# A layer of recurrent mixing with experts: start loads reordered, five late sums moved from TensorE to VectorE, new instruction orders

## What was changed

The identity (the first 128 columns of the constants) is loaded ahead of the other constants, with a semaphore of its own; the weights are issued by SyncE between the loads of `x`, in order of use, and the two matrices of the channel layer after the last `x`. GpSimd writes the token numbers after four of its `first` steps. For chunks 11 to 15 TensorE now only computes the shared expert's product in the bank, and VectorE adds the routed rows from SBUF to the bank and writes the sum to SBUF, where ScalarE takes its silu. A wait of `make_s` on the previous chunk is added. The hand-written orders of TensorE, ScalarE, GpSimd and VectorE are new from end to end; below are the start and the end of them.

```diff
 EARLY = 11
 ADDED = 13
 SUMS = list(range(CHUNKS))
-ON_VECTOR = (0, 1, 2, 3, 4, 5, 6, 7, 8, 9, 10)
 def program(nc, x, vecs, cst, att_w, f_kw, f_vw, gate_w, sh_up, sh_dn, ex_w, out):
...
-        s_w = sem("vectors_constants_router_loaded")
+        s_w, s_wc = sem("vectors_identity_loaded"), sem("constants_router_loaded")
...
             return s_kk, n + 1
         def summed(p):
-            before = sum(1 for m in SUMS[:p] if m in ON_VECTOR)
-            return (s_fd, before + 1) if SUMS[p] in ON_VECTOR else (s_fy, p - before + 1)
+            return s_fd, p + 1
         def transposed(eng, t):
...
                     sp.wait_ge(s_xn, c - 3)
                 sp.dma_start(tiles(XI[c % 4][:, :]), rows(x, c)).then_inc(s_xi[c % 4], 16)
-            for c in range(4):
-                load_x(c)
+            load_x(0)
+            load_x(1)
+            sp.dma_start(SUP[:, :], sh_up).then_inc(s_wu, 16)
+            sp.dma_start(ATT[:, :], att_w).then_inc(s_wa, 16)
+            load_x(2)
+            load_x(3)
+            sp.dma_start(CST[:, P:NCST], cst[:, P:NCST]).then_inc(s_wc, 16)
+            sp.dma_start(SDN[:, :], sh_dn).then_inc(s_wd, 16)
             sp.wait_ge(s_pad, 2)
             sp.dma_start(xs_dram[EXPERTS * REGION:XROWS, :].rearrange("(n p) c -> p n c", p=P),
                          PAD[:, :].unsqueeze(1).to_broadcast([P, SPARE, XROW])).then_inc(s_fill, 16)
...
+            sp.dma_start(FKW[:, :], f_kw).then_inc(s_wf, 16)
+            sp.dma_start(FVW[:, :], f_vw).then_inc(s_wf, 16)
             sp.dma_start(out[0:ADDED * CHUNK // 2, :], x[0:ADDED * CHUNK // 2, :]).then_inc(s_pre, 16)
             sp.dma_start(out[ADDED * CHUNK // 2:ADDED * CHUNK, :], x[ADDED * CHUNK // 2:ADDED * CHUNK, :]).then_inc(s_pre, 16)
             sp.wait_ge(s_map, 1)
...
                 if q == 0:
+                    pe.wait_ge(s_xt, m + 1)
                     if m > 1:
                         pe.wait_ge(s_sh, m - 1)
-                    elif m == 0:
-                        pe.wait_ge(s_xt, 1)
...
             def final_sum(m):
-                p = SUMS.index(m)
-                pe.wait_ge(s_fr_in[p % 4], 16 * (p // 4 + 1))
-                if any(n not in ON_VECTOR for n in SUMS[:p]):
-                    pe.wait_ge(s_fw, p)
-                else:
+                if m == EARLY:
                     pe.wait_ge(s_hx, XTILES)
                     pe.wait_ge(s_xh, XTILES + 4)
+                else:
+                    pe.wait_ge(*summed(SUMS.index(m - 1)))
                 b = RING[2]
-                nc.tensor.matmul(b[:, :], ident, RR[p % 4], start=True, stop=False)
-                if m < EARLY:
-                    nc.tensor.matmul(b[:, :], ident, part(XT, m, CHUNK), start=False, stop=True).then_inc(s_fy, 1)
-                    return
                 pe.wait_ge(s_hs, 2 * m + 2)
                 h = HS[m % 2]
                 for j in range(TPC):
                     for q in range(EQ):
                         last = nc.tensor.matmul(part(b, j, CH), h[:, q * CHUNK + j * P:q * CHUNK + (j + 1) * P],
-                                                part(SDN, q, CH), start=False, stop=(j + q == TPC + EQ - 2))
+                                                part(SDN, q, CH), start=(q == 0), stop=(q == EQ - 1))
                 last.then_inc(s_fy, 1)
...
-            pe.wait_ge(s_w, 16 * 3)
+            pe.wait_ge(s_w, 16 * 2)
             first_transpose(0)
             z1_transpose(0)
             pe.wait_ge(s_wu, 16)
             shared_part(0, 0)
+            pe.wait_ge(s_wc, 16 * 2)
             logits(0)
...
             final_sum(11)
             late_part(13, 0)
+            final_sum(12)
+            z2_transpose(14)
+            late_part(13, 1)
             ffn_value(13, 2)
             ffn_value(13, 3)
-            late_part(13, 1)
-            final_sum(12)
-            z2_transpose(14)
-            late_part(14, 0)
-            final_sum(13)
             ffn_receptance(14)
             ffn_key(14, 0)
-            late_part(14, 1)
+            late_part(14, 0)
             ffn_key(14, 1)
             ffn_key(14, 2)
+            ffn_key(14, 3)
+            late_part(14, 1)
+            attention_out(15)
+            final_sum(13)
+            late_part(15, 0)
             ffn_value(14, 0)
-            ffn_key(14, 3)
+            late_part(15, 1)
             ffn_value(14, 1)
+            z2_transpose(15)
             ffn_value(14, 2)
-            attention_out(15)
-            late_part(15, 0)
+            ffn_value(14, 3)
             final_sum(14)
-            late_part(15, 1)
-            z2_transpose(15)
-            ffn_value(14, 3)
-            final_sum(15)
             ffn_receptance(15)
             ffn_key(15, 0)
             ffn_key(15, 1)
             ffn_key(15, 2)
+            ffn_key(15, 3)
+            final_sum(15)
...
-            for dst, src, s in ((VEC[:, 0:NVEC], vecs, s_w), (CST[:, :], cst, s_w), (GW[:, :], gate_w, s_w),
-                                (SUP[:, :], sh_up, s_wu), (ATT[:, :], att_w, s_wa), (SDN[:, :], sh_dn, s_wd),
-                                (FKW[:, :], f_kw, s_wf), (FVW[:, :], f_vw, s_wf)):
-                act.dma_start(dst, src).then_inc(s, 16)
+            act.dma_start(VEC[:, 0:NVEC], vecs).then_inc(s_w, 16)
+            act.dma_start(CST[:, 0:P], cst[:, 0:P]).then_inc(s_w, 16)
+            act.dma_start(GW[:, :], gate_w).then_inc(s_wc, 16)
...
             def final_part(m):
                 act.wait_ge(*summed(SUMS.index(m)))
-                y = part(XT, m, CHUNK) if m in ON_VECTOR else RING[2][:, :]
-                nc.scalar.activation(part(XT, m, CHUNK), y, ACT.Silu).then_inc(s_fw, 1)
+                nc.scalar.activation(part(XT, m, CHUNK), part(XT, m, CHUNK), ACT.Silu).then_inc(s_fw, 1)
             nc.scalar.preload_act_table_set("natural_log_exp_and_others")
-            act.wait_ge(s_w, 16 * 3)
+            act.wait_ge(s_w, 16 * 2)
             nc.scalar.activation(vec(V_W), vec(V_DECAY), ACT.Exp).then_inc(s_w0, 1)
             nc.scalar.preload_act_table_set("silu_and_others")
             first_xn(0)
+            first_xt(0)
+            make_h1(0)
             first_xn(1)
...
             def token_numbers():
-                pool.wait_ge(s_w, 16 * 3)
+                pool.wait_ge(s_wc, 16 * 2)
...
                     nc.gpsimd.dma_start(rows(out, m), xn(m), accum_op=ALU.add).then_inc(s_out[p % 4], 16)
-            token_numbers()
             first(0)
             first(1)
+            second_rstd_of_first()
             first(2)
-            second_rstd_of_first()
             first(3)
+            token_numbers()
             first(4)
...
-            first(9)
+            pool.wait_ge(s_tok, 1)
             scatter_rows(0)
...
             def make_s(c):
                 dve.wait_ge(s_kv, c + 1)
                 dve.wait_ge(s_tf, c + 1)
+                if c > 0:
+                    dve.wait_ge(s_s, c)
...
                 p = SUMS.index(m)
                 dve.wait_ge(s_fr_in[p % 4], 16 * (p // 4 + 1))
-                dve.wait_ge(s_sh, m + 1)
-                nc.vector.tensor_tensor(part(XT, m, CHUNK), part(XT, m, CHUNK), RR[p % 4], ALU.add).then_inc(s_fd, 1)
+                if m < EARLY:
+                    dve.wait_ge(s_sh, m + 1)
+                    y = part(XT, m, CHUNK)
+                else:
+                    dve.wait_ge(s_fy, m - EARLY + 1)
+                    y = RING[2][:, :]
+                nc.vector.tensor_tensor(part(XT, m, CHUNK), y, RR[p % 4], ALU.add).then_inc(s_fd, 1)
...
             first_stats(0)
             first_aggregate(0)
             first_stats(1)
+            decay_of_state()
             first_aggregate(1)
-            first_stats(2)
-            decay_of_state()
-            first_aggregate(2)
             first_bias(0)
             second_variance(0)
+            first_bias(1)
+            make_z1(0)
+            first_stats(2)
+            first_aggregate(2)
             first_stats(3)
-            first_bias(1)
+            make_d1(0)
+            first_bias(2)
             first_aggregate(3)
-            first_bias(2)
-            make_z1(0)
+            time_mixes(0)
             first_bias(3)
-            second_variance(1)
...
             final_part(3)
-            late_part(12, 0)
+            final_sum(9)
+            make_x2(14)
+            final_sum(10)
+            late_part(12, 1)
+            final_sum(11)
+            bias_of_x2(14)
+            late_part(13, 0)
             final_part(4)
-            final_sum(9)
             final_part(5)
             final_part(6)
+            channel_mixes(14)
+            make_s(13)
+            late_part(13, 1)
             final_part(7)
...
-            final_part(13)
             late_part(14, 1)
             make_x2(15)
+            final_sum(13)
+            final_part(10)
             late_part(15, 0)
             bias_of_x2(15)
-            late_part(15, 1)
             channel_mixes(15)
             make_s(14)
+            final_sum(14)
```

(358 more changed lines are left out.)

941 lines of the change are left out of this document (430 added, 511 removed).

## What the kernel has to compute

```python
xn = layernorm(x)
# s: one recurrent layer on xn
h = ln(xn, ln1); hx = shift(h)                        # by one token
k, v, r = mix(h, hx, tmk) @ kw.T, mix(h, hx, tmv) @ vw.T, mix(h, hx, tmr) @ rw.T
x2 = xn + (sigmoid(r) * wkv(k, v)) @ ow.T             # wkv: scan over the 256 tokens
h = ln(x2, ln2); hx = shift(h)
kk = square(relu(mix(h, hx, f_tmk) @ f_kw.T))         # 512 wide
s = x2 + sigmoid(mix(h, hx, f_tmr) @ f_rw.T) * (kk @ f_vw.T)
# g: a shared expert and the best of eight routed ones, on xn
shared = (silu(xn @ wg.T) * (xn @ wu.T)) @ wd.T       # 256 wide
routed = the same with the weights of expert argmax(xn @ gate_w.T), on xn * score
out = x + s * silu(shared + routed)
```

## Where the time went without the edit

| | |
|---|---|
| time, median of 3 runs | 479.38 us (477.01 to 481.17) |
| profiled execution | 480.98 us, its span 478.9 us |
| TensorE (PE) busy | 432.0 us, 90% of the span |
| VectorE (DVE) busy | 402.4 us, 84% |
| ScalarE (ACT) busy | 345.9 us, 72% |
| GpSimd (POOL) busy | 300.8 us, 63% |
| mean granted clock of TensorE | 0.975 of full |

### Profiler output for the unedited kernel

One profiled execution on the slowest core, in us unless ns is written; L12 is line 12 of the kernel. 1 busy time (PEld: TensorE's weight loads), 2 busy tenths in 40 slices (PEclk: granted clock), 3 DMA queues, 4 the chain that ended last, 5 costly groups with the idle time before them and its releaser, 6 DMA issues. The chain is left out here.

```text
span 478.9 us, 9416 instructions
## 1 busy us (share of the span) xinstructions
PE 432.0 (90%) x2645; PEld 327.7 (68%) x2645; DVE 402.4 (84%) x908; ACT 345.9 (72%) x667; POOL 300.8 (63%) x292
## 2 busy tenths in 40 slices
PE   0998978997989999999999898989999979698995
PEld 0576657664657796978788786878787766365773
DVE  4499977999989799879989979798959998987362
ACT  3779758472978786978888686869768859864543
POOL 6134887777777677778588756776668663177000
PEclk9998997999999999999999999999999999699998
DMA  8322651112612644364356444555455533699201
GB/s 264 90 68 64 218 200 51 47 51 87 222 35 51 176 137 136 118 189 140 123 155 193 136 130 137 146 165 171 139 169 162 150 95 93 148 186 187 46 0 44
DMA packets 55058, 61.30 MB, mean 128 GB/s; under 512 B 5904, under 2 KB 43153, under 8 KB 54944
## 3 DMA queue, kind: packets, MB, share of 16 engines
q1 hardware_dynamic: 42672, 47.11, 33.8%
q0 software_dynamic: 11184, 11.94, 11.0%
q10 hardware_dynamic: 1152, 1.67, 1.1%
HBM read 46.97 MB, written 17.59 MB: 135 GB/s over the span
## 5 line engine op out<-in xcount | busy, mean ns | idle before, releaser
L1625 POOL DMA_INDIRECT routed_out<-xh,xs x71 | 83.1, 1170 | 56.9 <-ACT xh L1045 32.8
L481 PEld LDWEIGHTS bank_ring<-xh,ew 128*128 128x128 f32 x568 | 71.2, 192 | 17.6 <-issue 14.5
L1613 POOL DMA_INDIRECT tokens_by_expert<-xn,pos x64 | 68.9, 1076 | 20.7 <-issue 20.7
L481 PE MATMUL bank_ring<-xh,ew 128*128 128x128 f32 x568 | 75.2, 275 | 3.0 <-DVE hx L2191 3.0
L425 PEld LDWEIGHTS bank_out<-fvw,kk 128*128 128x128 f32 x512 | 61.3, 192 | 8.9 <-issue 7.5
L425 PE MATMUL bank_out<-fvw,kk 128*128 128x128 f32 x512 | 63.2, 275 | 0.0
L1620 POOL TENSOR_SCALAR xs<-xs 128x128 f32<-128x128 f32 x71 | 57.2, 808 | 8.1 <-DMA xs<-tokens_by_expert 6.3
L495 PE MATMUL bank_ring<-ew,hx 128*128 128x128 f32 x284 | 43.4, 275 | 0.0
L1014 ACT ACTIVATE kk<-rk 128x512 f32<-128x512 f32 x64 | 39.7, 628 | 1.4
L1035 ACT ACTIVATE px<-bank_ring 128x256 f32<-128x256 f32 x71 | 26.9, 379 | 15.2 <-PE bank_ring L481 14.7
L495 PEld LDWEIGHTS bank_ring<-ew,hx 128*128 128x128 f32 x284 | 37.4, 192 | 0.6 <-ACT xh L1045 0.3
(11 more groups left out here) (183 smaller groups left out, 1071.5 us busy)
## 6 DMA issues: line engine op xcount, KB each, us to landing
ew<-ex_w SPq DMA_DIRECT2D x71, 384.0 KB, 3.2
xi<-x SPq DMA_DIRECT2D x19, 256.0 KB, 3.1
xs<-tokens_by_expert SPq DMA_DIRECT2D x71, 66.0 KB, 2.7
ew<-routed_out SPq DMA_DIRECT2D x16, 256.0 KB, 2.9
out<-x SPq DMA_DIRECT2D x2, 1664.0 KB, 12.7
out<-xn POOLq DMA_DIRECT2D x13, 256.0 KB, 7.4
routed_out<-xh,xs POOLq DMA_INDIRECT x71, 3.4
tokens_by_expert<-xn,pos POOLq DMA_INDIRECT x64, 2.3
```

What stands on the lines that cost most here:

```text
L481: last = nc.tensor.matmul(part(GU[n % 2], q, P), part(w, q, P), xt[:, 0:P], start=True, stop=True)
L1613: nc.gpsimd.indirect_dma_start(xs_dram, bass.IndirectOffsetOnAxis(ap=POS[:, t:t + 1], axis=0), XN[:, t * XROW:(t + 1) * XROW], None).then_ ...
L1625: nc.gpsimd.indirect_dma_start(routed_dram, bass.IndirectOffsetOnAxis(ap=XS[(n - 2) % NXS][:, CH:CH + 1].bitcast(i32), axis=0), XH[n % NXH ...
```

## On the chip

Change in run time: -3.0%.

The kernel after takes 465.96 us (median of 10 runs, 463.11 to 467.69) against 479.84 us (10 runs beside it, 477.01 to 483.1): the ratio is 0.9695, with a 95% interval of 0.9661 to 0.973, so 13.9 us less. Its profiled execution took 464.76 us, with a span of 462.6 us.

What follows compares the result with a forecast made beforehand. The prediction took TensorE to bound most of the kernel, busy for 432 of 479 us. It subtracted 3, 4 and 0.5 us from 479.4 to reach about 472 us, with a range of 464.5 to 479.5.

Steps and rivals of the forecast that it cites:

- The start: Start of the kernel: the bias ahead of chunk 2's statistics and earlier loads take 3 us off, most lasting to the end.
- The products: End of the kernel: ten identity matmuls of chunks 11 to 15 leave TensorE, taking 4 us off the chain.
- The orders: New engine orders: only 0.5 us counted on, around 405 to 415 us, and none elsewhere.
- the largest gap: Around 405 to 415 us: TensorE busy only 5.86 us, VectorE full at 9.96 us, half clock in the 5 us behind.
- The way to the other side: New orders open another 4 us TensorE gap; half clock behind costs about 5 us more, ending at 481 us.

## Looking back

### Why the prediction found the direction and only half of the size

The main cause: the new orders of the four engines from the first expert slot on shorten TensorE's waits for short steps that stood late in VectorE's queue. With the new orders among the expert slots in place, and only the end in the old order, the time fell from 0.9969 to 0.9807 of the kernel before, 7.8 us, more than half of the 14 us; in that stretch the same 1687 matmuls took 247.3 us in place of 254.0, with 6.1 us without work in place of 11.8. That it is these orders is shown; which of the moved steps do it is read from the waits (six waits for the channel layer's mixes on VectorE, 5.6 us, became two, 3.2 us) and was not tried step by step, nor engine by engine.

The prediction summed three terms, 3 us for an earlier start, 4 us for five identity products that TensorE is spared, 0.5 us for the new orders, and came to 472 us; the kernel takes 465.96.

- The start, 3 us: right in size. The bias of chunk 0 stood behind the statistics of chunk 2. TensorE's first matmul moved from 12.50 to 8.95 us, and a kernel with the new loads and first steps, and the old order behind them, gained 3.5 us. That the two agree is luck in part: in the execution with 12.50 us those statistics waited 1.57 us for their data, in two other kernels with the old start the first matmul was at 10.86 and 11.32 us. Between the profiles of the two kernels that differ by the start alone it is 1.8 us earlier and the last matmul 3.8 us, so part of the 3.5 us came behind it. The new orders of the rest up to the first expert slot added 0.4 us, nothing that can be told from noise. How much of the 3.5 us is the loads and how much the order was not separated.
- The products, 4 us (5.1 less 0.5 for overlap is 4.6; 4 was taken): of the right sign in the new kernel, wrong as an independent term. Put back into the new kernel they cost 5 us by the times (1 to 9.5), and 2.5 us in the traces of the stretch in which they stand. But moved to VectorE in the old orders they brought no gain: 1.0051 of the kernel before. The prediction read the chain that ended last as TensorE's from 414 us to the end, and VectorE as mostly idle where the sums fall. Neither is so: in the kernel before, the chain leaves TensorE at 431.96 us for ScalarE and VectorE and comes back at 440.44 us, with the product of chunk 12 off it, and VectorE is busy for 34 of the 56 us from chunk 13 to the last matmul. Work spared on TensorE only comes off where what the next instruction reads is ready: with the sums moved TensorE came earlier to the transpose of chunk 14, waited 4.04 us there in place of 1.51, started it only 0.7 us earlier, and ran at half clock behind it. Moving one step of 0.15 us, the bias that this transpose hangs on, ahead of five longer ones gave 3.9 us back. The new orders have it there too.
- The orders, 0.5 us: this is the step that failed, by its size. The prediction looked at the largest gap, saw that the order did nothing for it, and counted on nothing elsewhere. The gap did stay: TensorE is idle for 5.3 us in it in place of 4.1, so the 0.5 us isn't found there, and the granted clock is at 0.50 behind it still. But TensorE's waits of 0.3 to 1.5 us between the expert slots, 11.2 us in 254, were left out of the sum, and half of that time went (5.6 us is left); with the clock at full in both, this is 6.7 us in the traces and 7.8 us by the runs. The orders behind the slots brought 5.4 us more (2 to 9), beside sums that alone had cost 2.4 us; there, too, the wait for the bias of chunk 14 shrank, from 3.2 to 1.2 us.
- The way to the other side that the prediction named, a new gap of 4 us with a stretch at half clock behind it: it is what happened when the sums were moved without the orders (4.04 us of waiting, then two pairs of matmuls at 1.91 us in place of 1.02). The half clock cost less there than the 5 us put down for it: from that transpose to the receptance of chunk 14, TensorE took 6.4 us in place of 4.0 without the products, 2.4 us more. In the kernel after it didn't happen.

The account, by ratios times 479 us: sums alone +2.4, start -3.5, orders up to the first slot -0.4, orders among the slots -7.8, orders behind them -5.4, in all -14.7 in rounded terms; the ratio itself gives 14.6 us, and the medians are 13.9 apart. Each ratio is good to 0.2% to 0.4% on either side, 1 to 2 us, so the start, the slots and the end stand clear, the loss by the sums alone only just, and the orders up to the first slot not at all.

### What to carry to other kernels

When an engine is busy for 90% of the span, add up its short waits in each stage as well as the longest gap: 13 waits of 0.3 to 1.5 us, 11.2 us in all, were more here than the five products, and half of them went by order alone. Follow the chain that ended last piece by piece: where it leaves the busiest engine, work taken off that engine ahead of the place turns into waiting. A step of 0.15 us that a long chain hangs on belongs ahead of the long steps beside it in the in-order queue. Work moved off the bounding engine pays only if what that engine reads next is ready earlier as well; so try such a move together with the order, and not by itself.

### What the runs showed of the hardware

GpSimd and VectorE instructions take longer side by side. In the kernel before, GpSimd's product of 128x512 took 2.92 us where the median of its twelve is 1.27, and the two VectorE products beside it took 3.83 us together where one takes 0.69:

```profile
433.83 2.92 POOL L1606 TENSOR_TENSOR rw<-den_num,lq 128x512 f32<-128x512 f32 x1
```

```profile
433.48 3.83 DVE L2204 TENSOR_TENSOR xn<-xt,xn 128x512 f32<-128x512 f32 x2
```

The same three took 2.92 and 3.96 us in the kernel with only the sums moved, and 2.93 and 3.97 us in the one with the bias moved as well. Three such products one after another would take 0.69 + 1.27 + 0.69 = 2.65 us and end at 436.13 us; VectorE's second one ended at 437.31. In the kernel after, a bias of 128x4 that takes 0.15 us elsewhere took 2.25 us beside the same product of GpSimd, which took 1.80 us there. No run tried this by itself. The Trainium skill, "SBUF — State Buffer", section "SBUF: two separate sides", says that a VectorE operation with two SBUF inputs and a GpSimd operation that reads SBUF take turns on a shared pair of ports, each for its whole instruction. The traces agree that they don't overlap freely. That the three came out 1.2 us longer than turns alone would make them is a difference, and there the measurement stands; its cause is open, and GpSimd also issued stores just before and behind its product.
